# ScalarE's order ahead of the attention steps, and six pieces of work in other steps

### What does this kernel compute?

```python
def _dcoef(weight, style):
    return jax.lax.rsqrt(jnp.einsum('oi,bi->bo', jnp.square(weight), jnp.square(style)) + EPS_DM)
x = x * s1[:, None, :]
x = (x - mu) * jax.lax.rsqrt(var + EPS_IN)
q = heads(jnp.einsum('bsh,oh->bso', x, q_weight) * q_dc[:, None, :])
k = heads(jnp.einsum('bsh,oh->bso', x, k_weight) * k_dc[:, None, :])
v_flat = jnp.einsum('bsh,oh->bso', x, v_weight) * v_dc[:, None, :] * s2[:, None, :]
attn = jax.nn.softmax(jnp.einsum('bhqd,bhkd->bhqk', q, k) * scale, axis=-1)
out = jnp.einsum('bhqk,bhkd->bhqd', attn, v)   # then w_weight, w_dc, plus the skip by u_weight, u_dc
...
d = range_scale * jnp.tanh(beta * delta)
scale = scale * jnp.exp2(d)
...
x = x + ffn(cond(x))
```

### Which lines change?

ScalarE's list ahead of the steps is put in another order: the two copies of the second turned half come before the demodulation's root and the high parts; Tanh and Exp of the FFN's deltas come after the stack copies; the squares of two weights and of three style rows move into steps 4, 5, 8 and 9. Of the four squares of q and k, ScalarE makes three where it made two, and VectorE one where it made two. VectorE makes the low part of the second q half after the path is chosen. The middle warm-up has 26 transposes where it had 40. Ten pieces of spare work and four of VectorE's alone (the FFN weight's rounding, two groups of sums of squares, the remaining demodulation) stand in other steps.

```diff
--- before.py
+++ after.py
@@ -25,7 +25,7 @@
 
 
 
-WARM_UP = (28, 40, 12)
+WARM_UP = (28, 26, 12)
 
 LN_EPS = 1e-5
 DEMOD_EPS = 1e-8
@@ -102,11 +102,11 @@
 
 
     spare_at = {-2: ("v", 0, 0), -1: ("v", 0, 1), 1: ("v", 0, 2), 3: ("v", 0, 3),
-                8: ("xT", 1, 0, 0), 9: ("xT", 1, 1, 0), 12: ("qk", 1, 0, 0), 14: ("qk", 1, 0, 1), 16: ("qk", 1, 1, 0), 18: ("qk", 1, 1, 1),
-                21: ("norm", 1), 24: ("xT", 1, 0, 1), 25: ("xT", 1, 1, 1), 28: ("v", 1, 0), 33: ("v", 1, 1),
+                9: ("xT", 1, 0, 0), 11: ("xT", 1, 1, 0), 12: ("qk", 1, 0, 0), 14: ("qk", 1, 0, 1), 16: ("qk", 1, 1, 0), 18: ("qk", 1, 1, 1),
+                21: ("norm", 1), 25: ("xT", 1, 0, 1), 27: ("xT", 1, 1, 1), 29: ("v", 1, 0), 33: ("v", 1, 1),
                 38: ("qk", 2, 0, 0), 40: ("qk", 2, 0, 1), 42: ("qk", 2, 1, 0), 44: ("qk", 2, 1, 1), 46: ("wT", 4), 48: ("norm", 2),
-                50: ("skip", 0), 52: ("skip", 1), 54: ("wT", 3), 57: ("v", 1, 2), 60: ("v", 1, 3), 64: ("ffnT",),
-                66: ("cond", 0, 0), 69: ("cond", 0, 1), 72: ("qk", 3, 0, 0), 74: ("qk", 3, 0, 1), 76: ("qk", 3, 1, 0), 78: ("qk", 3, 1, 1),
+                50: ("skip", 0), 52: ("skip", 1), 54: ("wT", 3), 56: ("v", 1, 2), 58: ("v", 1, 3), 65: ("ffnT",),
+                68: ("cond", 0, 0), 70: ("cond", 0, 1), 72: ("qk", 3, 0, 0), 74: ("qk", 3, 0, 1), 76: ("qk", 3, 1, 0), 78: ("qk", 3, 1, 1),
                 81: ("norm", 3), 83: ("cond", 1, 0), 85: ("cond", 1, 1), 88: ("ffn", 0), 90: ("cond", 2, 0), 92: ("cond", 2, 1),
                 96: ("ffn", 1), 98: ("cond", 3, 0), 101: ("cond", 3, 1), 104: ("ffn", 2), 109: ("ffn", 3),
                 113: ("cond", 4, 0), 115: ("cond", 4, 1), 117: ("cond", 5, 0), 120: ("cond", 5, 1), 122: ("ffn", 4)}
@@ -297,7 +297,7 @@
             return ap.rearrange("p (n i) -> p n i", i=QUANT_BLOCK)
 
         def squares_by(r):
-            return 2 + 2 * QH * r
+            return 1 + 2 * QH * r
 
         def by_tile(ap):
             return ap.rearrange("p (t n) -> p t n", t=2)
@@ -412,8 +412,7 @@
                              e_y[:, u % 2, :].rearrange("p (k h) -> p k h", k=2)).then_inc(out_stored[u % 2], 16)
 
             for m in (1, 0):
-                for i in range(2):
-                    wait_first_parts(sp, i)
+                wait_first_parts(sp, m)
                 for jp in range(JP):
                     load_tile(sp, m, 0, jp, other_half[m], slice(BANK, S))
             load_stacks(0, 1)
@@ -561,6 +560,11 @@
                             select[rows, m, part, :].rearrange("p (d s) -> p d s", s=SEG)[:, :, first:second + 1:second - first],
                             ident[rows, rows].unsqueeze(2).to_broadcast([32, 32, 2]), ACT.Copy)
             ins.then_inc(select_made, 1)
+            def demod_root():
+                act.wait_ge(sums_made, 2 * C)
+                cols = demod_cols(0, (0, 1))
+                nc.scalar.activation(demod[:, 1, cols], demod[:, 0, cols], ACT.Sqrt).then_inc(root_taken, 1)
+
             square_styles(0, 0)
             root_of_variance(0)
             act.wait_ge(qk_w_loaded, 16 * 2)
@@ -573,33 +577,38 @@
             root_of_variance(1)
             act.wait_ge(vwu_loaded, 16 * 3)
             square_weight(2, vwu_raw[:, 0, :, :])
-            act.wait_ge(sums_made, 2 * C)
-            cols = demod_cols(0, (0, 1))
-            nc.scalar.activation(demod[:, 1, cols], demod[:, 0, cols], ACT.Sqrt).then_inc(root_taken, 1)
             evacuate_weight(2, wv_T[:])
-            act.wait_ge(ffn_loaded, 64)
-            nc.scalar.activation(delta[:, 1, :], delta[:, 0, :], ACT.Tanh, scale=DELTA_BETA).then_inc(act_step, 1)
+            for kc in range(C):
+                evacuate_x(kc, 1)
+            demod_root()
             act.wait_ge(demod_done, 1)
             for m in range(2):
                 high_parts(m, 0)
-            for kc in range(C):
-                evacuate_x(kc, 1)
-            square_weight(3, vwu_raw[:, 1, :, :])
-            square_weight(4, vwu_raw[:, 2, :, :])
+            act.wait_ge(hi_made, 2)
+            nc.scalar.activation(squares[:, 1, 0:BANK], parts[:, 1, 0, 0:BANK].bitcast(F32), ACT.Square).then_inc(squared_late, 1)
             for m in range(2):
                 act.wait_ge(job_done, job["qk", m, 1] + 1)
                 nc.scalar.activation(squares[:, m, BANK:S], bank_of(("qk", m, 1)), ACT.Square, scale=demod_col(m, 0, 0)).then_inc(squared_late, 1)
+            for m in range(2):
                 high_parts(m, 1)
             for jp in range(JP):
                 for m in (1, 0):
                     first_stack(m, jp)
+            act.wait_ge(ffn_loaded, 64)
+            nc.scalar.activation(delta[:, 1, :], delta[:, 0, :], ACT.Tanh, scale=DELTA_BETA).then_inc(act_step, 1)
             act.wait_ge(act_step, 1)
             nc.scalar.activation(delta[:, 0, :], delta[:, 1, :], ACT.Exp, scale=DELTA_RANGE * math.log(2.0)).then_inc(delta_ready, 1)
-            square_styles(0, 1)
-            for i in range(2):
-                square_styles(1, i)
 
             for g in range(ALL):
+                if g == 4:
+                    square_weight(3, vwu_raw[:, 1, :, :])
+                if g == 5:
+                    square_weight(4, vwu_raw[:, 2, :, :])
+                if g == 8:
+                    square_styles(0, 1)
+                if g == 9:
+                    for i in range(2):
+                        square_styles(1, i)
                 for h in range(2):
                     i = 2 * g + h
                     act.wait_ge(scores_ready, i + 1)
@@ -745,12 +754,11 @@
                 name = ("qk", m, half)
                 low_parts(0, m, half, bank_of(name)).then_inc(read_bank(name), 1)
 
-            for m in range(2):
-                dve.wait_ge(hi_made, m + 1)
-                first_low_parts(m, 0)
-                square(m, 0)
-            dve.wait_ge(hi_made, QH + 1)
-            first_low_parts(0, 1)
+            dve.wait_ge(hi_made, 1)
+            square(0, 0)
+            first_low_parts(0, 0)
+            dve.wait_ge(hi_made, 2)
+            first_low_parts(1, 0)
 
             def remaining_demodulation():
                 rsqrt(demod, slice(2 * C, 10 * C)).then_inc(demod_done, 1)
@@ -785,6 +793,7 @@
             choose_path(0)
             dve.wait_ge(hi_made, QH + 2)
             first_low_parts(1, 1)
+            first_low_parts(0, 1)
 
             def round_fp4(val, magic):
 
@@ -987,15 +996,15 @@
                     square_sums(0, (3, 4))
                 if g == 22:
                     square_sums(1, (0, 1))
+                if g == 24:
+                    square_sums(1, (2, 3))
                 if g == 26:
-                    square_sums(1, (2, 3))
-                if g == 27:
                     square_sums(1, (4,))
-                if g == 29:
+                if g == 28:
                     remaining_demodulation()
                 if g in BIAS_AT:
                     add_bias(*BIAS_AT[g])
-                if g == 55:
+                if g == 60:
                     quantise_ffn_weight()
 
             for i, u in enumerate(AFTER):
@@ -1128,9 +1137,10 @@
                 else:
                     half = name[1]
                     if half == 0:
-                        pe.wait_ge(squared, 2)
+                        pe.wait_ge(squared, 1)
+                        pe.wait_ge(squared_late, 1)
                     else:
-                        pe.wait_ge(squared_late, 2)
+                        pe.wait_ge(squared_late, 3)
                     ins = square_lengths(bank, [(0, half), (1, half)])
                 ins.then_inc(job_done, 1)
 
@@ -1139,8 +1149,8 @@
                 early_job(name)
                 if name == ("wT", 1):
                     warm_up(ps[:, 2, :], WARM_UP[1])
-            wait_evacuated(pe, ("qk", 0, 1))
-            warm_up(ps[:, 2, :], WARM_UP[2])
+            wait_evacuated(pe, ("norm", 0))
+            warm_up(ps[:, 4, :], WARM_UP[2])
 
             def spare_job(name):
```

### What does the profiler show before the change?

One profiled execution on the slowest core, in us unless ns is written; L12 is line 12 of the kernel. 1 busy time (PEld: TensorE's weight loads), 2 busy tenths in 40 slices (PEclk: granted clock), 3 DMA queues, 4 the chain that ended last, 5 costly groups with the idle time before them and its releaser, 6 DMA issues.

```text
span 358.8 us, 5521 instructions
## 1 busy us (share of the span) xinstructions
PE 332.7 (93%) x2072; PEld 137.1 (38%) x2072; DVE 199.1 (55%) x501; ACT 261.6 (73%) x308; POOL 24.2 (7%) x35
## 2 busy tenths in 40 slices
PE   6968998999899999999898999999999999999944
PEld 6734533233233233343333333244434333433632
DVE  3944365688856273645824483818280943444593
ACT  6466769777979877888876868869697798868000
POOL 4000000000000000000010020002030200012020
PEclk9978999999999999999999999999999999999985
DMA  7800376001706700570045000450174000001002
GB/s 210 273 3 7 97 179 190 3 0 41 174 23 46 247 5 3 142 212 2 0 106 132 2 15 2 115 121 11 36 185 98 16 32 29 0 16 46 0 0 90
DMA packets 15829, 26.06 MB, mean 73 GB/s; under 512 B 7728, under 2 KB 9648, under 8 KB 15408
## 3 DMA queue, kind: packets, MB, share of 16 engines
q1 hardware_dynamic: 15792, 25.58, 28.0%
HBM read 6.96 MB, written 2.10 MB: 25 GB/s over the span
## 4 chain that ended last, share of the span: by engine, by line
PE 74%; DVE 18%; ACT 3%; issue 2%; DMA 1%; SPq 0%; DVEq 0%; ACTq 0%
PE ps L1266 30%; PE ps L1248 19%; PE ps L1039 8%; PE ps L1085 5%; PE ps L1067 4%; PE ps L1089 4%; DVE pv_scaled L862 4%; PE ps L1098 2%; DVE pv_T L852 2%; ACT probs L610 1%; DMA probs<-in_x_dram 1%; PE ps L1075 1%; DVE bn L657 1%; DVE attn_T L866 1%; DVE small L798 1%
## 5 line engine op out<-in xcount | busy, mean ns | idle before, releaser
L610 ACT ACTIVATE probs<-ps 128x1024 f32<-128x1024 f32 x256 | 239.3, 1045 | 58.4 <-PE ps L1248 56.9
L1266 PE MATMUL ps<-probs,v_cur 128*32 128x512 f32 x1024 | 136.1, 604 | 0.9 <-DVE pv_T L852 0.5
L1248 PE MATMUL ps<-q_stack,k_stack 64*128 64x512 f32 x512 | 94.9, 448 | 1.0 <-ACT q_stack L552 1.0
L1248 PEld LDWEIGHTS ps<-q_stack,k_stack 64*128 64x128 f32 x512 | 39.4, 184 | 108.5 <-ACT probs L610 84.7
L1266 PEld LDWEIGHTS ps<-probs,v_cur 128*32 128x32 f32 x1024 | 20.4, 108 | 49.0 <-issue 39.9
L1039 PE MATMUL ps<-xn_T,wqk_T 128*128 128x512 f32 x64 | 33.8, 660 | 4.6 <-ACT xn_T L536 4.4
L862 DVE TENSOR_TENSOR pv_scaled<-pv_T,pv_inverse 32x256 f32<-32x256 f32 x64 | 31.2, 488 | 1.2
L798 DVE TENSOR_REDUCE small<-ps 128x16 f32<-128x512 f32 x8 | 5.5, 685 | 41.4 <-PE ps L1089 41.4
L852 DVE STREAM_TRANSPOSE pv_T<-ps 128x512 f32<-128x512 f32 x16 | 11.4, 716 | 30.6 <-PE ps L1266 30.6
L905 DVE TENSOR_SCALAR parts<-ps,demod 128x512 fp32r<-128x512 f32 x12 | 8.9, 738 | 26.0 <-PE ps L1039 25.7
L1039 PEld LDWEIGHTS ps<-xn_T,wqk_T 128*128 128x128 f32 x64 | 12.0, 205 | 19.6 <-issue 19.0
(11 more groups left out here) (124 smaller groups left out, 228.9 us busy)
## 6 DMA issues: line engine op xcount, KB each, us to landing
q_stack<-parts SPq DMA_DIRECT2D x56, 128.0 KB, 2.6
k_stack<-parts SPq DMA_DIRECT2D x56, 128.0 KB, 3.0
x_res<-in_x_dram SPq DMA_DIRECT2D x3, 1024.0 KB, 4.9
out_dram<-late SPq DMA_DIRECT2D x8, 256.0 KB, 2.5
probs<-in_x_dram SPq DMA_DIRECT2D x2, 256.0 KB, 4.4
probs<-in_x_dram SPq DMA_DIRECT2D x1, 512.0 KB, 6.3
k_stack<-parts SPq DMA_DIRECT2D x8, 64.0 KB, 2.1
q_stack<-parts SPq DMA_DIRECT2D x8, 64.0 KB, 2.1
```

Of the source, the lines that this page charges most:

```text
L610: nc.scalar.activation(probs[:, at:at + 2 * BANK], ps[:, bank:bank + 2, :].rearrange("p a n -> p (a n)"), ACT.Exp, scale=SCALE).then_inc(e ...
L1248: ins = nc.tensor.matmul(ps[:, 2 * (i % S_BUFS) + tile, :], k_stack[rows, a, h, kt * P:(kt + 1) * P], q_stack[rows, a, h, qh * BANK:(qh + ...
L1266: ins = nc.tensor.matmul(ps[j * HEAD_W:(j + 1) * HEAD_W, PV_BANK, :], v_cur[:, a, kt, j, :], probs[:, at:at + BANK], start=(kt == 0), stop ...
```

### What were the times without the change?

| what | value |
|---|---|
| time, median of 3 runs | 360.23 us (359.74 to 361.51) |
| the profiled execution, its own time | 360.66 us |
| its span in the trace | 358.8 us |
| TensorE busy | 332.7 us (93%) |
| ScalarE busy | 261.6 us (73%) |
| VectorE busy | 199.1 us (55%) |
| ScalarE table load at 19.82 us, ahead of Tanh | 1.28 us |
| ScalarE Exp of the scores | 256 of 1045 ns |
| granted TensorE clock, 20 to 24, 24 to 27, 27 to 30 us | 0.77, 0.50, 0.66 |
| granted TensorE clock, 30 to 220 us | 1.00 |

### What happened to the run time?

The edit saved 2.5% of the run time.

| | kernel before | kernel changed |
|---|---|---|
| median | 360.35 us (359.74 to 361.51, 4 runs) | 351.24 us (350.32 to 352.35, 4 runs) |
| span of the profiled execution | 358.8 us | 349.0 us |

The ratio is 0.9747, with a 95% interval of 0.9712 to 0.9782: 9.1 us less. A run over 1.5% above the fastest of its kernel counts as slow and is left out of the ratios; only two are, both of the kernel with the copies late (358.76 and 358.87 us).

The account below looks back on a forecast made before the run. Two places were taken to matter: the stretch before the first scores at 34.87 us and a few steps in which TensorE waits. Gains of 6.0 + 2.5 = 8.5 us gave 351.7 us, range 348.5 to 355.5.

Parts of the forecast that it names:

- The copies' place: Ahead of the steps: second half's copies go before the demodulation root and end near 20.1 us; TensorE had idled 3.57 us.
- The clock: Second projection, ahead of the steps: at full clock from about 20.2 to 23.9 us, where it took 6.35 us.
- The first scores at 28.9 and 6.0 us gained: Stretch ahead of the steps: ScalarE's list reaches about 28.0 us, first scores come at 28.9, 6.0 us earlier than 34.87.
- The table load beside the wait for scores: At the first scores: load (1.28 us), Tanh and Exp overlap them; first softmax Exp near 29.8, without holding TensorE.
- Steps 8 to 11 regain nothing: Steps 8 to 11: no gain, as ScalarE works without a break there and gets 1.1 us of style squares.
- The other steps: Waits of 1.3, 1.6 and 1.4 us give 4.3, less about 1.8 where emptied steps become ScalarE-bound: 2.5 us net.

Follow-up runs that it names:

- the kernel with the copies late: Changed kernel with only ScalarE's two copies of the second turned half put back behind the demodulation's root, its wait and two high parts: 356.29 us, ratio 0.9885.
- the steps changed alone: Kernel before with only the pieces of spare work and VectorE's own in the new steps: 357.09 us against 359.91, ratio 0.9908.

### Why was the prediction right, and where one step missed?

The forecast was 351.7 us; the kernel took 351.24, 9.1 us less than before.

Main cause: TensorE reaches the first scores 6.5 us earlier (28.38 us in place of 34.87). With all pieces of the steps put back where they were, the kernel still took 354.18 us, and its lead in the trace stood at 6.36 us to the last step. The 6.5 us are the wait ahead of the second projection (3.57 us before, 0.83 after: 2.7), its matmuls at the full clock (6.35 and 3.67 us: 2.7) and the second turn, which starts 1.0 us earlier (19.00 and 17.99).

**The copies' place, forecast as the heart of it: held.** ScalarE copied the second turned half only after a table load, Tanh and two high parts; TensorE stood still for 3.57 us and then ran eight projection matmuls in 6.35 us. With the copies first, the wait is 0.83 us and the matmuls take 3.67. With only these two copies put back behind the high parts, the kernel gained 4.1 us on the kernel before in place of 9.1, and its lead at the first v product was 2.1 us in place of 6.5.

**The clock, forecast at full rate: held.** Granted clock 1.00 from 16 to 28 us, 0.50 from 24 to 27 before. Filling the old wait with 28 idle transposes, and moving nothing, made the projection take 3.67 us and brought 2.8 us in the trace and 2.1 by the medians: the clock's share. The Trainium skill, page "TensorE: Matmul & The Clock Gate", section "What's actually happening", has two rates only, 1.2 GHz after idling and 2.4 GHz after sustained activity. This trace agrees: the projection's weight loads start 0.43 us apart at a clock of 1.00 and 0.86 us apart (24.59, 25.45) at 0.50.

**The first scores at 28.9 and 6.0 us gained: slightly under.** 28.38 and 6.5. The forecast had the second turn wait for VectorE's norming until 18.2 us, and it did: the norming ended at 17.93 and released the load of the turn's weights at 17.98. Each link behind it ended a little sooner than forecast: the copies at 19.8 (20.1), the demodulation at 20.9 (21.4), the last stack copy at 27.6 (28.0). With 40 transposes in the middle warm-up in place of 26, the norming had ended 0.4 us before TensorE's own list let the turn begin, the turn ran 1.5 us later, and the kernel took 353.0 us. So the 14 transposes left out brought about 1.5 us, up to where VectorE's norming sets the turn's start.

**The table load beside the wait for scores, forecast as free: held.** The load of 1.28 us ended at 28.90 and the first Exp of the scores began at 29.29, while TensorE made the first v projection. From the first scores to the first v product it was 6.15 us in both kernels. On the load's size the Trainium skill, page "ScalarE: Activation LUTs", section "What ACT_TABLE_LOAD costs", names about 1283 ns and about 1380 ns of drain for each switch. The trace agrees with the first, and shows no second: the copy of wv_T ended at 19.80 before, the load ran from 19.82 to 21.10, and Tanh began at 21.12. The measurement decides, so a switch costs 1.3 us here.

**Steps 8 to 11 regain nothing: held.** The lead went from 6.49 to 6.57 us. ScalarE's list there, in the changed kernel:

```profile
48.52 0.44 ACT L528 ACTIVATE ww_T<-styles 128x256 f32<-128x256 f32 x1
48.82 1.96 ACT L619 ACTIVATE probs<-ps 128x1024 f32<-128x1024 f32 x2
50.63 0.76 ACT L528 ACTIVATE ww_T<-styles 128x256 f32<-128x256 f32 x2
51.24 7.46 ACT L619 ACTIVATE probs<-ps 128x1024 f32<-128x1024 f32 x8
```

The style squares (48.52, 50.63) stand among Exps that follow one another without a break, and behind them TensorE waits 0.51 us for ScalarE (at 52.36). With the pieces moved in the same way in the kernel before, where no squares stand in these steps, the lead over steps 0 to 12 grew by 0.97 us instead of 0.08. So beside the Exps alone the moved turns still pay about 1 us, and the squares take it.

**The other steps, 4.3 us of waits less 1.8 "where the emptied steps become bound by ScalarE", 2.5 net: the size was right and its reason wrong. This is the step that failed.** The forecast set waits of TensorE that the moved pieces would end against a loss to ScalarE. The waits brought 1.23 + 2.76 = 4.0 us. That is after what ScalarE took back, and this was no more than the 0.5 us by which the lead fell between step 60 (9.46) and step 65 (8.93), where the steps last 1.73 to 1.91 us in place of 1.66. What was given back, 1.6 us, is a new wait of 1.84 us ahead of the projection of step 74. The timeline of VectorE, TensorE and GpSimd there:

```profile
192.57 1.07 PE L1276 MATMUL ps<-probs,v_cur 128*32 128x512 f32 x8
192.68 0.69 DVE L807 TENSOR_REDUCE small<-ps 128x16 f32<-128x512 f32 x1 [9.24 <-PE ps L1098]
...
195.90 1.98 PE L1048 MATMUL ps<-xn_T,wqk_T 128*128 128x512 f32 x4
...
197.10 0.71 DVE L861 STREAM_TRANSPOSE pv_T<-ps 128x512 f32<-128x512 f32 x1
197.28 1.28 POOL L495 TENSOR_TENSOR late<-ffn_tmp 128x512 f32<-128x512 f32 x1 [19.32 <-DVE ffn_tmp L803]
...
198.14 2.74 DVE L871 TENSOR_TENSOR pv_scaled<-pv_T,pv_inverse 32x256 f32<-32x256 f32 x4
198.63 1.11 POOL L500 TENSOR_TENSOR late<-late,block_pow 128x512 bf16<-128x512 f32 x1
...
201.55 0.70 DVE L914 TENSOR_SCALAR parts<-ps,demod 128x512 fp32r<-128x512 f32 x1
202.29 0.75 DVE L745 SCALAR_TENSOR_TENSOR parts<-ps,demod,parts 128x512 fp32r<-128x512 f32 x1
...
203.09 1.98 PE L1048 MATMUL ps<-xn_T,wqk_T 128*128 128x512 f32 x4 [1.84 <-DVE parts L745]
```

The projection of step 72 (195.90) fills the spare bank by 197.9. But VectorE has only begun to round the cond piece at 192.68, one step later than in the old order; then come the transpose of a finished chunk (197.10), its scaling (2.74 us) and its second transpose, and only at 201.55 the q part that reads the spare bank. TensorE needs this bank at about 201.2 and gets it at 203.09. Before, the same chain ended one step of TensorE sooner, and the wait was 0.23 us. With only the cond pieces one step earlier (67 and 69) the wait was 0.23 us again, and the kernel took 349.74 us. So moving cond from 66 and 69 to 68 and 70 took away the wait of 1.6 us at step 66, and went one step too far. That 1.6 us were lost where 1.8 were forecast is luck, and so, in part, is a forecast within 0.5 us of the time.

### What carries over to other kernels?

When an engine that feeds TensorE works through a list, put first what TensorE can't go on without, and read the cost of a wait there twice: its length, and the matmuls behind it at the lower clock. A warm-up that still runs when its data is there delays all that stands behind it (the first rows were normed at 11.77 us in the kernel before, and turned at 13.19); count its length against the moment the data is ready. Before a piece is moved to a later step, follow the engine that empties its buffer through the next fixed duty (here the chunk every eight steps): the free slot ends where that duty begins.

### What did the runs show of the hardware that was not expected?

- The clock after equal waits is not equal. The wait of 1.84 us ahead of step 74 left it at 1.00 in the changed kernel and at 0.57 with the steps changed alone, where the projection took 3.66 us and not 1.98. The eight projection matmuls after a wait of 3.4 to 3.6 us took 6.35, 5.25 and 5.14 us in three executions. So single traces differ by 1 to 2 us where nothing was changed.
- VectorE's four scalings of a chunk take 1.70 us at step 7 of the kernel before, and 2.74 us where GpSimd multiplies beside them (197.28 to 199.74); the longest of the four takes 1176 ns, the shortest 418. The Trainium skill, page "SBUF — State Buffer", section "SBUF: two separate sides", says that a VectorE operation with two SBUF inputs and a GpSimd one that reads SBUF shut each other out for a whole instruction. The durations fit that: in either trace the 12 chunks without a GpSimd multiplication beside them take 1.70 to 1.72 us, and the four with one 2.73 to 3.17. No run here took GpSimd's work away. The longer scaling stands in the kernel before too, so it is part of the wait at step 74 and no part of the difference.
